# Graph attention over 4096 nodes: the softmax weights' high halves turned by TensorE, their low halves turned by DMA

## What was changed

TensorE turns only the high bf16 half of each f32 weight, as it lies in the f32 words, in four groups of 128 x 1024 into bf16 banks of PSUM; ScalarE copies these. VectorE makes the low halves from the weights in SBUF, before they are turned, and four DMA transposes a strip turn them, SBUF to SBUF, on the queue that also carries the loads of `adj` and the mask stores. q is kept as one f32 tensor and split per strip by ScalarE and GpSimd. The accumulator has two banks, read by VectorE directly. GpSimd's two mask operations are cut in four pieces each. The normalisation runs two strips behind, not one.

```diff
-                pT_high = [sb(c2, f"pT_high{i}", [D, 512], BF16) for i in range(4)]
-                pT_low = [sb(c2, f"pT_low{i}", [D, 512], BF16) for i in range(4)]
+                hiT = [sb(c2, f"hiT{i}", [D, PART], BF16) for i in range(NP)]
+                low = sb(c2, "low", [D, N], BF16)
+                lowT = sb(c2, "lowT", [D, T, D], BF16)
...
-                ps_t = [pb(c2, f"ps_t{i}", [D, 512]) for i in range(3)]
-                ps_a = pb(c2, "ps_acc", [D, 2, D])
+                ps_t = [pb(c2, f"ps_t{i}", [D, PART], BF16) for i in range(2)]
+                ps_a = [pb(c2, f"ps_acc{i}", [D, 512]) for i in range(2)]
...
+                    def turn_low(c, b, k):
+                        s = 4 * c + b
+                        sp.wait_ge(low_done, 4 * s + k + 1)
+                        sp.sem_inc(turn_gate, 1)
+                        if not (isinstance(s, int) and s == 0):
+                            sp.wait_ge(pv_done, 8 * s + 2 * k - 6)
+                            sp.sem_inc(turn_gate, 1)
+                        sp.dma_start(lowT[:, 8 * k:8 * k + 8, :], low[:, part(k)], transpose=True).then_inc(lowT_in[k], 16)
...
+                    def period(c, b):
+                        turn_low(c, b, 2)
+                        turn_low(c, b, 3)
+                        if has(c, b, 4):
+                            load(*at(c, b, 4))
+                        if has(c, b, 2):
+                            store(*at(c, b, 2))
+                        if has(c, b, 1):
+                            turn_low(*at(c, b, 1), 0)
+                            turn_low(*at(c, b, 1), 1)
...
-                        nc.gpsimd.tensor_scalar(mask_bytes[b % 2][:], adj_sb[b % 2][:], 1.0, 0.0, ALU.min, ALU.max).then_inc(bytes_ready, 1)
+                        for k in range(NP):
+                            last = nc.gpsimd.tensor_scalar(mask_bytes[b % 2][:, part(k)], adj_sb[b % 2][:, part(k)], 1.0, 0.0,
+                                                           ALU.min, ALU.max)
+                        last.then_inc(bytes_ready, 1)
...
-                    def low_part(s, j):
-                        dve.wait_ge(pT_ready, 8 * s + j + 1)
-                        nc.vector.tensor_tensor(pT_low[j % 4][:], ps_t[j % 3][:], pT_high[j % 4][:],
-                                                ALU.subtract).then_inc(low_ready, 1)
+                    def low_part(s, b, k):
+                        dve.wait_ge(exp_done, 4 * s + k + 1)
+                        wait(dve, lowT_in[k], 16 * s)
+                        p = scores[b % 2][:, part(k)]
+                        nc.vector.tensor_tensor(low[:, part(k)], p, high_half(p), ALU.subtract).then_inc(low_done, 1)
...
-                        steps.do(nc.vector.tensor_tensor(acc_sb[:, 0, :], acc_sb[:, 0, :], acc_sb[:, 1, :], ALU.add))
-                        nc.vector.scalar_tensor_tensor(out=att[:], in0=acc_sb[:, 0, :], scalar=inv_sum[:, 1:2], in1=bv_rep[:],
+                        steps.do(nc.vector.scalar_tensor_tensor(out=acc_sb[:], in0=ps_a[b % 2][:, D:2 * D], scalar=inv_sum[:, 1:2],
+                                                                in1=bv_rep[:], op0=ALU.mult, op1=ALU.add))
+                        nc.vector.scalar_tensor_tensor(out=att[:], in0=ps_a[b % 2][:, 0:D], scalar=inv_sum[:, 1:2], in1=acc_sb[:],
...
-                    def transpose(s, b, j):
+                    def turn_high(s, b, k):
+                        pe.wait_ge(exp_done, 4 * s + k + 1)
+                        wait(pe, hiT_ready, 4 * s + k - 1)
+                        high = high_half(scores[b % 2][:, part(k)])
+                        for i in range(8):
+                            block_of = slice(D * i, D * i + D)
+                            last = nc.tensor.transpose(ps_t[k % 2][:, block_of], high[:, block_of], ident_half[:])
+                        last.then_inc(t_done, 1)
+
+                    def times_v(s, b, j):
                         if j % 2 == 0:
-                            pe.wait_ge(exp_done, 4 * s + j // 2 + 1)
+                            pe.wait_ge(hiT_ready, 4 * s + j // 2 + 1)
+                            pe.wait_ge(lowT_in[j // 2], 16 * s + 16)
...
+                            high = hiT[j // 2][:, D * (t % 8):D * (t % 8) + D]
+                            nc.tensor.matmul(acc[:, 0:2 * D], high, v_parts[:, t, :, :], start=(t == 0), stop=False)
+                            last = nc.tensor.matmul(acc[:, 0:D], lowT[:, t, :], v_parts[:, t, 0, :], start=False,
+                                                     stop=(t == T - 1))
...
+                    def period(c, b):
                         s, bn = 4 * c + b, (b + 1) % 4
+                        before, ahead, ahead2 = has(c, b, -1), has(c, b, 1), has(c, b, 2)
+                        turn_high(s, b, 0)
+                        if before:
+                            times_v(s - 1, b + 1, 4)
...
+                        turn_high(s, b, 1)
...
+                        turn_high(s, b, 2)
+                        if before:
+                            times_v(s - 1, b + 1, 7)
+                        if ahead2:
+                            make_scores(s + 2, (b + 2) % 4, 0)
+                        times_v(s, b, 0)
+                        turn_high(s, b, 3)
+                        times_v(s, b, 1)
```

More of the change, by code:

```diff
@@ L370, in q_product, with q_copy @@
                     return nc.tensor.matmul(ps[:], turned[0][:], hT[:, cols(c)], start=True, stop=True)
[L372 to L377, removed]
+                def q_copy(ps, c):
+                    return nc.vector.tensor_scalar(q_sb[:, cols(c)], ps[:], bias[:, 2:3], None, ALU.add)
                 def k_product(ps, c):
@@ L405, in build @@
                                       vector_end=copy_extras),
-                                 [(q_product, q_high, q_low), (k_product, k_high, k_low), (v_product, v_high, v_low)],
+                                 [(k_product, k_high, k_low), (v_product, v_high, v_low), (q_product, None, q_copy)],
                                  (sem("first_high_out"), sem("first_product_read")), x_in)
             mask_ready = sem("mask_ready")
[L415 to L420, removed]
+            q_ready, q_low_ready = sem("q_strip_ready"), sem("q_low_ready")
+            s_ready, masked = sem("scores_ready"), sem("scores_masked")
+            max_ready, exp_done, low_done = sem("max_ready"), sem("exp_done"), sem("low_parts_made")
+            t_done, hiT_ready, pv_done = sem("high_parts_turned"), sem("hiT_ready"), sem("pv_done")
+            lowT_in = [sem(f"low_parts_turned{k}") for k in range(NP)]
+            att_ready, att_exp_ready, epi_done = sem("att_ready"), sem("att_exp_ready"), sem("epilogue_done")
+            att_cut, turn_gate = sem("att_cut"), sem("low_turn_gate")
             own, pool_own = sem("vector_steps"), sem("pool_steps")
@@ L436, in build, with part, has, at @@
                 att_exp = sb(c2, "att_exp", [D, D], F32)
+                mask_bytes = [sb(c2, f"mask_bytes{i}", [D, N], U8) for i in range(2)]
                 ps_s = [pb(c2, f"ps_s{i}", [D, PART]) for i in range(2)]
-                ps_t = [pb(c2, f"ps_t{i}", [D, 512]) for i in range(3)]
-                ps_a = pb(c2, "ps_acc", [D, 2, D])
-                mask_bytes = [sb(c2, f"mask_bytes{i}", [D, N], U8) for i in range(2)]
+                ps_t = [pb(c2, f"ps_t{i}", [D, PART], BF16) for i in range(2)]
+                ps_a = [pb(c2, f"ps_acc{i}", [D, 512]) for i in range(2)]
                 block = c2.enter_context(nc.Block())
+                def part(k):
+                    return slice(PART * k, PART * k + PART)
+                def has(c, b, off):
+                    return not isinstance(c, int) or 0 <= 4 * c + b + off < T
+                def at(c, b, off):
+                    return (c + (b + off) // 4, (b + off) % 4)
+                def strip_cols(n):
+                    return bass.ds(n * D, D) if not isinstance(n, int) else slice(n * D, n * D + D)
                 def all_periods(eng, period):
                     for b in range(4):
-                        period(0, b, 2)
+                        period(0, b)
                     with eng.Fori(1, NC - 1) as c:
                         for b in range(4):
-                            period(c, b, 2)
+                            period(c, b)
                     for b in range(4):
-                        period(NC - 1, b, min(3 - b, 2))
+                        period(NC - 1, b)
                 @block.sync
@@ L469, in _ @@
                     store(0, 1)
[L470 to L475, removed]
+                    turn_low(0, 0, 0)
+                    turn_low(0, 0, 1)
+                    def period(c, b):
[8 more added lines that the diff above has]
+                            turn_low(*at(c, b, 1), 1)
+                    all_periods(sp, period)
                     for b in range(2):
@@ L482, in _, with pass_gate @@
                     pool.wait_ge(gate_ready, 1)
+                    def pass_gate(b):
```

(174 more changed lines are left out.)

44 lines of the change are left out of this document (16 added, 28 removed).

## The computation

```python
def layer0(x, adj, Wq, bq, Wk, bk, Wv, bv):      # x 4096x128, called on relu(layernorm(x))
    q, k, v = x @ Wq.T + bq, x @ Wk.T + bk, x @ Wv.T + bv
    scores = q @ k.T / sqrt(128)
    scores = where(adj > 0, scores, -9e15)
    return elu(softmax(scores, axis=-1) @ v)
# x = x + layer0(relu(layernorm(x))); x = x + layer1(relu(layernorm(x)))
```

## Where the time went without the edit

| what | value |
|---|---|
| median of 3 runs | 844.09 us (843.63 to 844.32) |
| profiled execution | 843.2 us, span 841.4 us |
| first layer's strips | about 50 to 556 us of the span |
| PE, DVE, ACT, POOL busy, whole span | 92%, 73%, 67%, 36% |
| 300 to 500 us: PE, DVE, ACT, POOL busy of 200 us | 186.93, 160.88, 134.06, 111.26 us |
| DMA engines busy, 200 to 400 us | 46.8%, 32.49 MB moved |
| load of `adj`, 2048 KB, issue to landing | 8.0 us (median of 32) |
| mask bytes to DRAM, 512 KB | 8.7 us (median of 32) |
| granted TensorE clock, 90 to 500 us | 1.00 of full speed |

### Its profile

One profiled execution on the slowest core, in us unless ns is written; L12 is line 12 of the kernel. 1 busy time (PEld: TensorE's weight loads), 2 busy tenths in 40 slices (PEclk: granted clock), 3 DMA queues, 4 the chain that ended last, 5 costly groups with the idle time before them and its releaser, 6 DMA issues. The chain is left out here.

```text
span 841.4 us, 17904 instructions
## 1 busy us (share of the span) xinstructions
PE 771.5 (92%) x6229; PEld 657.5 (78%) x6229; DVE 618.2 (73%) x1358; ACT 566.9 (67%) x1159; POOL 303.6 (36%) x238
## 2 busy tenths in 40 slices
PE   4979999999999999999999999968599999999997
PEld 2558888788788788788888888856488888888886
DVE  4847778778778778778778778659856755775672
ACT  5937767667667667667657657758588779777911
POOL 1087466466466466465465463124200000000000
PEclk9979999999999999999999999979799999999999
DMA  8069353643643543544544510045023344333200
GB/s 306 8 205 361 135 176 127 213 163 125 212 162 129 207 162 132 205 162 135 207 157 137 208 54 26 1 86 116 1 58 85 74 83 99 68 73 87 60 10 11
DMA packets 83338, 105.67 MB, mean 126 GB/s; under 512 B 68448, under 2 KB 75104, under 8 KB 79200
## 3 DMA queue, kind: packets, MB, share of 16 engines
q1 hardware_dynamic: 82560, 104.87, 39.8%
q10 hardware_dynamic: 576, 0.26, 0.1%
q0 software_dynamic: 160, 0.00, 0.0%
HBM read 69.47 MB, written 18.87 MB: 105 GB/s over the span
## 5 line engine op out<-in xcount | busy, mean ns | idle before, releaser
L554 ACT ACTIVATE pT_high<-ps_t 128x512 bf16<-128x512 f32 x256 | 151.8, 594 | 158.5 <-PE ps_t L711 157.6
L1248 PE MATMUL ps_x<-v,big 128*128 128x258 bf16 x2048 | 231.9, 274 | 2.3 <-issue 2.3
L1248 PEld LDWEIGHTS ps_x<-v,big 128*128 128x128 fp8e4 x2048 | 198.9, 98 | 32.5 <-issue 2.4
L721 PE MATMUL ps_acc<-v_parts,pT_high 128*128 128x256 bf16 x1024 | 196.7, 273 | 27.7 <-DVE pT_low L630 27.4
L618 DVE CUSTOM_DVE_ANT_0 scores<-ps_s,mask_neg 128x1024 f32<-128x1024 f32 x128 | 156.2, 1221 | 71.7 <-issue 71.7
L630 DVE TENSOR_TENSOR pT_low<-ps_t,pT_high 128x512 bf16<-128x512 f32 x256 | 171.3, 687 | 20.3 <-ACT pT_high L554 17.1
L722 PE MATMUL ps_acc<-v_parts,pT_low 128*128 128x128 bf16 x1024 | 182.7, 219 | 0.0
L548 ACT ACTIVATE scores<-scores,neg_max 128x1024 f32<-128x1024 f32 x128 | 146.2, 1144 | 13.6 <-DVE neg_max L624 13.6
L711 PE MATMUL ps_t<-ident,scores 128*128 128x128 f32 x1024 | 154.3, 273 | 0.5 <-DVE pT_low L630 0.5
L789 ACT ACTIVATE big<-s_block,s_col 128x512 fp8e4<-128x512 f32 x224 | 139.7, 718 | 0.0
L721 PEld LDWEIGHTS ps_acc<-v_parts,pT_high 128*128 128x128 bf16 x1024 | 100.1, 98 | 44.1 <-DVE pT_low L630 35.0
(11 more groups left out here) (133 smaller groups left out, 733.1 us busy)
## 6 DMA issues: line engine op xcount, KB each, us to landing
adj_sb<-in_adj SPq DMA_DIRECT2D x32, 2048.0 KB, 8.0
mask_bytes_dram<-mask_bytes SPq DMA_DIRECT2D x32, 512.0 KB, 8.7
x_sb<-in_x SPq DMA_DIRECT2D x8, 256.0 KB, 8.1
out<-res SPq DMA_DIRECT2D x32, 64.0 KB, 1.5
big<-mask_bytes_dram SPq DMA_TRANSPOSE x32, 4.5
raw_w<-in_L_gnn_Wq ACTq DMA_DIRECT2D x1, 64.0 KB, 3.1
raw_w<-in_L_gnn_Wk ACTq DMA_DIRECT2D x1, 64.0 KB, 3.6
raw_w<-in_L_gnn_Wv ACTq DMA_DIRECT2D x1, 64.0 KB, 4.9
```

The costliest lines, as they stand in the source:

```text
L554: nc.scalar.activation(pT_high[j % 4][:], ps_t[j % 3][:], ACT.Copy).then_inc(pT_ready, 1)
L721: nc.tensor.matmul(ps_a[:], pT_high[j % 4][:, part], v_parts[:, t, :, :], start=(t == 0), stop=False)
L1248: last = nc.tensor.matmul(ps_x[b % 2][k][:], by_key_tile(m, t)[:, b], v1[k][:, t, :].bitcast(BF16), start=(t == 0), stop=(t == T - 1))
```

## A guess before measuring

TensorE was to set the pace at 12.9 us a strip, with DMA and VectorE close behind, so 14.0 us was expected; 1.7 us saved over about 30 strips is 50 us, 844 - 50 = 794 us, range 762 to 850 us.

## Measured

Change in run time: -2.5%.

The kernel takes 822.34 us (821.93 to 824.39, 4 runs) against 844.21 us of the kernel before in the same session (843.63 to 844.52): ratio 0.9747, 95% interval 0.9729 to 0.9764. It is 22 us faster; 50 us had been forecast. The profiled execution has a span of 819.8 us.

A forecast was written before the change was run, and what follows sets the result against it.

The forecast's parts named there:

- TensorE's saving: TensorE, per strip: thirty-two transposes in bf16 (about 0.055 us) instead of f32 (0.11 us) save 1.8 us, leaving 12.9 us.
- The old wait for the low part: TensorE's idle time behind the subtraction of the low halves, 0.95 us a strip, should go.
- The DMA load: DMA queue: 7.3 us a strip before, four new transposes add up to 5.6 us, making 12.5 to 12.9 us.
- The fear that transposes and 2 MB loads would not overlap: DMA queue, strongest slower case: 8.0 us load plus four transposes of about 3 us, 20 us a strip, 973 us total.
- keeps such waits short: VectorE's SBUF-only subtraction beside GpSimd: quarter pieces of 0.9 us were to keep waits short, with VectorE at some 13 us.
- three engines near 13 us: Per strip: TensorE at 12.9 us, DMA at 12.5 to 12.9 and VectorE at some 13, so 14.0 us expected.
- an allowance up to 14.0 us a strip: Strip time expected at 14.0 us, not TensorE's 12.9, because three engines come near 13 us.

## Afterwards

### Why the prediction had the direction right and the size wrong

The forecast was 794 us, 50 us less than before; the change brought 22 us. The main cause of the measured outcome: the change takes TensorE's share down to 12.9 us a strip, as forecast, but turns the subtraction of the low halves into a VectorE instruction with two SBUF inputs, which shuts GpSimd out for about 1 us four times a strip: 3.8 us more for the eight pieces of its mask operations than they take undisturbed. GpSimd's round came from 11.3 to 15.1 us by it and became the strip's time, 15.03 us against 15.73 us before. With that subtraction replaced by an instruction of one SBUF input, a plain copy to bf16, the same kernel took 774.0 us in place of 822.3 us. With half of GpSimd's byte work left out and the subtraction kept it took 781.7 us.

Point by point:

- **TensorE's saving: right.** The forecast put a bf16 transpose at 0.055 us against 0.11 us for f32, 12.9 us of products a strip. Afterwards eight transposes stand 0.45 us before the next product (222.49 to 222.94 us), 0.056 us each. With one SBUF input and without the DMA transposes TensorE ran without a gap, at 12.90 us a strip.
- **The old wait for the low part: right, but replaced.** It went from 12.1 us in 200 to nothing, and 16.4 us of waiting for the low half of q, which GpSimd makes, came in. That wait is a symptom: with the piece that makes the low half of q moved forward in GpSimd's order the kernel took 819.0 us and the wait was 17.2 us.
- **VectorE: right.** Forecast at some 13 us of work a strip, it was busy 171.9 us of 200, 12.9 us a strip.
- **The DMA load: a little low, and without weight.** The forecast was 12.5 to 12.9 us busy a strip, from at most 5.6 us for the four transposes; the trace shows 13.3, of which 6.0 for the transposes. Without the transposes the kernel took 824.2 us, no less. Once GpSimd was freed they cost some 3 to 6 us: 774.0 us with them and 768.2 us without, 408.2 and 405.0 us for the strips of the profiled executions. The fear that transposes and 2 MB loads would not overlap, and the kernel would take 973 us, did not come true: a transpose landed 3.1 us after its issue (median), and a strip took 15.03 us, not 20.
- **The step that failed: "GpSimd in pieces of a quarter, 0.9 us, keeps such waits short, but VectorE gets to some 13 us".** It counted the shut-out on VectorE's side only, and never added up GpSimd. The sum went on with "three engines near 13 us" and an allowance up to 14.0 us a strip that no row backs; the fourth engine was at 15.1 us. By rows at hand it would have been 7.2 us for the masks (two times 3.6), 1.4 us for the three steps of the ELU, 0.5 us for the new low half of q, 0.6 us for three gates, and four times some 1.1 us (an estimate, from 0.69 us for half the size) of standing behind a subtraction: 14.1 us, already above the 14.0 us forecast. The pieces add more: four that nothing holds up take 4.05 and 4.43 us, not 3.60 and 3.61, 1.3 us a strip for both operations. That makes 15.4 us, and 15.1 was measured, as the hold-ups came to 3.8 us and not 4.4.
- **"Keeps such waits short" was also wrong in itself.** With the mask operations whole again the kernel took 788.8 us, 33 us less than with the pieces. The longest subtraction grew from 2.09 to 3.26 us, but the mean stayed (1.76 and 1.78 us), and GpSimd, the engine that mattered, did not pay the 1.3 us for pieces and was held up 3.2 us a round, not 3.8. That run had been expected at 820 to 870 us, by the same mistake as in the forecast: a look at the longest wait of VectorE and not at GpSimd's sum.

The Trainium skill, page "SBUF — State Buffer", section "Who interferes with whom", says that a VectorE instruction with two SBUF inputs contends with a GpSimd instruction that reads SBUF, that whichever issues first has the shared ports for its whole instruction, and that on this chip `tensor_reduce` never contends. The trace agrees: beside the reduce GpSimd's pieces took 1.04 and 1.05 us and the reduce 1.21 us; beside the subtraction the pieces took up to 2.06 us and the subtraction up to 2.09 us. The same section says that DMA never contends with a compute engine. The trace agrees here too: the subtraction took 1.76 us with the transposes and 1.76 us without.

After the change TensorE's granted clock in the steady part was 0.97 on the mean, against 1.00 before. That is not what made the strips long, as these stretches of the kernel after show (stretch, length, busy us of TensorE's products, its weight loads, VectorE, ScalarE and GpSimd, then granted clock, DMA share, GB/s):

```profile
220.00:235.00 15.00, 13.10 (x120) 10.75 (x120) 12.57 (x23) 9.85 (x17) 14.17 (x16) 1.00 0.91 248
250.00:265.00 15.00, 14.44 (x119) 11.90 (x120) 12.46 (x18) 7.82 (x16) 14.17 (x17) 0.89 0.86 243
```

The strip from 218.67 us and the one from 233.78 us ran at 1.00 and took 15.11 us each. The two around the stretch at 0.89, from 248.89 to 278.98 us, took 16.12 and 13.97 us, 30.1 us together: no more than two strips at the full clock.

What stays open: what the clock costs at the start of the layer, where it was 0.79 from 45 to 90 us, against 0.89 before. Nor was it tried how the one-input form does together with whole mask operations, or a one-input form that computes the true low part.

### What to carry to other kernels

Where work moves from PSUM into SBUF operands of VectorE, add up GpSimd's round as well as VectorE's: here each two-input instruction of 1.21 us cost GpSimd about 1 us. GpSimd's idle time can pay for that only as far as it goes: its own 11.3 us a strip grew to 15.1. An engine named as the releaser of a wait is worth following through its whole loop; here it had no idle place, and reordering brought 3 us where less work or fewer hold-ups brought 41 and 48 us. Cutting an instruction into pieces to shorten another engine's wait costs the engine that is cut: here 1.3 us a strip on the engine that set the pace.

### What the runs showed of the hardware

- Shut-out between VectorE and GpSimd by whole instructions: a subtraction of 128x1024 with f32 and bf16 inputs from SBUF takes 1.21 us alone and up to 3.26 us beside a GpSimd instruction of 3.6 us; a GpSimd instruction of one column, 0.19 us alone, took 1.04 us behind a subtraction.
- GpSimd pays for cutting: 128x4096 int32 to uint8 took 3.60 us whole and 4.05 us in four, 128x4096 uint8 to bf16 3.61 and 4.43 us.
- SBUF to SBUF DMA transposes of 128x1024 bf16: four a strip raised the queue's load from 7.3 us a strip (48.9% of 200 us, 13.3 strips) to 13.3 us, some 1.5 us each; SyncE took 1.24 us (median) to issue one, and at 102% queue share TensorE's weight loads waited for them 7.2 us in 200 and its products 0.9 us.
